# Reordering three engines where attention fills: the last Q product, its store, and two copies

### What is the reference?

```python
q = layernorm(x) @ W_q;  k, v = split(ctx @ W_kv)
attn = softmax((q @ k.T + position_bias) / DH**-0.5)    # per head
x = x + tanh(g_xattn) * ((attn @ v) @ W_proj)
h = relu(layernorm(x) @ W1[e] + b1[e])                  # e: the batch's expert
x = x + tanh(g_ffn) * (h @ W2[e] + b2[e])
```

### Which lines change?

On ScalarE in group 1 the last `take_hi` goes behind the copy of tile 2, and the store goes into group 2, behind the copies of tiles 7 to 9 and an exponential. In group 2 the copy of the first half of tile 5 goes ahead of the exponential of tile 11. On VectorE in group 1 the copy of the first half of tile 3 goes ahead of the bias addition of tile 10, and the last `take_lo` goes to the end of the group. Nothing changes on TensorE, GpSimd and SyncE.

```diff
                 for g in range(B):
                     t = NQ * g
-                    for j in range(t - 9, t - 4):
+                    for j in range(t - 9, t - 5):
                         late_exponent(h, j)
-                    copy_half(h, h3, t - 11, 0)
+                    if h == 0 and g == 2:
+
+                        copy_half(h, h3, t - 11, 0)
+                        late_exponent(h, t - 5)
+                    else:
+                        late_exponent(h, t - 5)
+                        copy_half(h, h3, t - 11, 0)
                     late_exponent(h, t - 4)
                     take_output(h, g - 3)
                     copy_half(h, h3, t - 9, 0)
...
                     copy_half(h, h3, t - 7, 0)
                     copy_half(h, h3, t - 7, 1)
                     late_exponent(h, t - 3)
+                    if h == 0 and g == 2:
+                        store(q_scr, NT - 1, B - 1, HB - 1, CT - 1, 2 * CT - 1)
                     if h == 0 and g == 1:
                         exponent(0, NQ - 1)
+                    copy_half(h, h3, t - 6, 1)
+                    if h == 0 and g == 1:
 
                         take_hi(NT - 1, OUTS - 1, 2 * CT - 1)
-                    copy_half(h, h3, t - 6, 1)
                     late_exponent(h, t - 2)
-                    if h == 0 and g == 1:
-                        store(q_scr, NT - 1, B - 1, HB - 1, CT - 1, 2 * CT - 1)
...
                     copy_half(h, h3, t - 6, 0)
-                    for j in range(t + 1, t + 3):
-                        if not (seam and j < NQ):
-                            add_bias(h, j)
                     if h == 0 and g == 1:
 
-                        take_lo(NT - 1, OUTS - 1, 2 * CT - 1)
-                    copy_half(h, h3, t - 5, 0)
+                        add_bias(h, t + 1)
+                        copy_half(h, h3, t - 5, 0)
+                        add_bias(h, t + 2)
+                    else:
+                        for j in range(t + 1, t + 3):
+                            if not (seam and j < NQ):
+                                add_bias(h, j)
+                        copy_half(h, h3, t - 5, 0)
                     copy_half(h, h3, t - 5, 1)
...
                     copy_half(h, h3, t - 2, 1)
+                    if h == 0 and g == 1:
+
+                        take_lo(NT - 1, OUTS - 1, 2 * CT - 1)
```

### What did one profiled run look like?

The page is one execution under the profiler, slowest core; times in us unless marked ns, Lnnn a source line. Parts: engine busy times, 40 slices in busy tenths (PEclk is TensorE's granted clock), DMA queues, the critical chain, the costliest instruction groups (busy, mean ns, idle before and its releaser), DMA issues.

```text
span 2006.5 us, 37498 instructions
## 1 busy us (share of the span) xinstructions
PE 1995.6 (99%) x13956; PEld 1595.9 (80%) x13956; DVE 1567.5 (78%) x2524; ACT 1292.0 (64%) x2327; POOL 993.4 (50%) x995
## 2 busy tenths in 40 slices
PE   9999999999999999999999999999999999999999
PEld 8888877777777777777777777888888888888887
DVE  6454559999999999999999996677766766767773
ACT  3323259999999999999999996664434443433441
POOL 1121227777777777778777786552311312311220
PEclk9999999999999999999999999999999999999999
DMA  8666578545556656555655544883253253234223
GB/s 300 224 211 219 196 249 223 167 123 162 166 155 178 179 130 164 148 167 162 189 153 133 158 133 117 270 295 112 64 195 104 66 177 100 84 126 153 95 63 116
DMA packets 150884, 322.31 MB, mean 161 GB/s; under 512 B 15538, under 2 KB 48306, under 8 KB 149170
## 3 DMA queue, kind: packets, MB, share of 16 engines
q1 hardware_dynamic: 119378, 262.25, 44.6%
q10 hardware_dynamic: 31328, 57.68, 7.8%
HBM read 246.47 MB, written 73.40 MB: 159 GB/s over the span
## 4 chain that ended last, share of the span: by engine, by line
PE 96%; ACT 1%; DVE 1%; issue 1%; DMA 1%; SPq 0%; ACTq 0%; DVEq 0%; POOL 0%; POOLq 0%
PE bank L1535 23%; PE bank L1726 17%; PE bank L1702 14%; PE bank L1420 13%; PE bank L1436 12%; PE bank L1553 12%; PE bank L1619 3%; PE bank L1478 1%; PE bank L1638 1%; DMA y<-y_scr 1%; PE bank L1453 1%; DVE h_sum L1322 0%; PE bank L1444 0%; ACT xs L690 0%; SPq L411 0%
## 5 line engine op out<-in xcount | busy, mean ns | idle before, releaser
L1083 DVE CUSTOM_DVE_ANT_0 xs<-bank,bias_sb 128x1024 f32<-128x1024 f32 x512 | 609.6, 1220 | 30.6 <-PE bank L1436 30.2
L690 ACT ACTIVATE xs<-xs,exp_bias 128x1024 f32<-128x1024 f32 x512 | 582.3, 1143 | 11.4 <-DVE exp_bias L1083 9.1
L571 POOL TENSOR_SCALAR xs<-xs,inv_sum 128x1024 f32<-128x1024 f32 x512 | 569.7, 1127 | 25.2
L1535 PEld LDWEIGHTS bank<-ident,xs 128*128 128x128 f32 x4096 | 467.7, 140 | 101.1 <-issue 44.3
L1535 PE MATMUL bank<-ident,xs 128*128 128x128 f32 x4096 | 536.3, 274 | 3.3 <-ACT probsT L654 1.7
L1145 DVE COPY probsT<-bank 128x512 f32<-128x512 f32 x512 | 334.4, 684 | 20.4 <-PE bank L1535 20.4
L1436 PE MATMUL bank<-pack 128*128 128x512 f32 x1024 | 347.5, 430 | 0.1
L654 ACT ACTIVATE probsT<-bank 128x512 f32<-128x512 f32 x512 | 289.9, 594 | 75.2 <-PE bank L1535 66.7
L567 POOL TENSOR_TENSOR inv_sum<-row_sum,minus_one 128x2 f32<-128x2 f32 x256 | 178.9, 699 | 218.3 <-ACT xs L690 218.3
L1553 PE MATMUL bank<-probsT,v_sb 128*32 128x256 f32 x4096 | 247.3, 382 | 0.0
L605 POOL TENSOR_TENSOR w_sum<-w_raw,w_sum 128x256 f32<-128x256 f32 x32 | 38.7, 1209 | 321.6 <-DVE wb_lo L1239 320.3
(11 more groups left out here) (152 smaller groups left out, 3116.4 us busy)
## 6 DMA issues: line engine op xcount, KB each, us to landing
bias_sb<-bias SPq DMA_DIRECT2D x128, 512.0 KB, 5.7
pack<-q_scr SPq DMA_DIRECT2D x128, 256.0 KB, 5.8
pack<-k_scr SPq DMA_DIRECT2D x128, 256.0 KB, 6.4
w_raw<-W SPq DMA_DIRECT2D x128, 256.0 KB, 2.8
k_scr<-qk_out ACTq DMA_DIRECT2D x32, 512.0 KB, 3.7
q_scr<-qk_out ACTq DMA_DIRECT2D x32, 512.0 KB, 7.7
w_raw<-W1c SPq DMA_DIRECT2D x32, 512.0 KB, 3.6
xin<-x SPq DMA_DIRECT2D x8, 1024.0 KB, 7.5
```

Source lines behind the costliest of these rows:

```text
L571: pool.tensor_scalar(xs[:, k, :], xs[:, k, :], inv_sum[:, k:k + 1], 0.0, ALU.mult, ALU.add).then_inc(normalised, 1)
L690: act.activation(xs[:, i, :], xs[:, i, :], ACT.Exp, bias=exp_bias[:, i:i + 1], scale=-1.0, accum_out=row_sum[:, i:i + 1]).then_inc(exp_rea ...
L1083: dve.tensor_tensor_reduce(out=xs[:, j % NX, :], in0=scores_bank(j), in1=bias_sb[:, qt, :], scale=-INV_SCALE, scalar=3.4e38, op0=ALU.add, ...
L1535: last = pe.transpose(bank[:, pT_bank(h3, j, half), k * P:(k + 1) * P], xs[:, j % NX, kt * P:(kt + 1) * P], ident[:, :])
```

### How fast was the old version?

| | us |
|---|---|
| median of 3 runs | 2009.02 (2008.24 to 2009.05) |
| profiled execution, its span | 2008.51, 2006.5 |
| TensorE (PE) busy | 1995.6 (99%) |
| VectorE (DVE) busy | 1567.5 (78%) |
| ScalarE (ACT) busy | 1292.0 (64%) |
| GpSimd (POOL) busy | 993.4 (50%) |

### What was expected?

TensorE, busy without a break after the first head's attention starts, was taken as the bound; VectorE coming 0.27 us earlier plus some 0.25 us of TensorE slack gave 0.5 us gained, carried to the end: 2008.5 us, range 2007.0 to 2009.8.

### Did it help?

Run time stayed within half a per cent, up by 0.18%.

| | before | changed |
|---|---|---|
| median of 17 runs, us | 2008.68 (2007.85 to 2009.86) | 2012.5 (2009.7 to 2014.14) |
| span of the profiled execution, us | 2006.5 | 2009.8 |
| granted clock, mean | 1.000 | 0.999 |

The ratio of the changed kernel to the kernel before is 1.0018, with a 95% interval of 1.0012 to 1.0025. The kernel is slower by 3.8 us in the medians. The range of the prediction ended at 2009.8.

What follows compares the result with a forecast made beforehand.

Steps and rivals of the forecast that it cites:

- The gain of the reordering: Where the first head's attention starts: of 3.3 us TensorE idle time, 0.5 us gained; other holes reopen as scores awaiting bias additions.
- The last batch's operands being in time: Store at about 306.5 us, its four loads landed by about 318, before scores at 318.5: off the path by under 1 us.
- From there TensorE is the bound and carries the 0.5 us to the end: From the scores of tile 18, at about 306.5 us, TensorE bounds the kernel and keeps the 0.5 us gained.
- The rival named: Store and last batch's loads take 2 us longer, TensorE waits 1.5 us: 2010.0 us; no chance of its own given.

### Why was the prediction wrong?

**The main cause of the measured outcome** is a backlog of loads. The store of the last Q product, issued 10 us later, holds back the whole queue of loads behind it, and the second head's first bias lands 2.4 us after VectorE could have used it. TensorE then waits 2.05 us, and its granted clock falls behind that wait. With the store alone made late the kernel took 2012.22 us; with the two copies alone moved it took 2008.43; and the changed kernel with one 1 MB load taken out of the way took 2008.21, against 2008.62 for the kernel before in the same runs. The changed kernel itself took 2012.5.

**The gain of the reordering was forecast nearly at its size, and in part by another path.** The claim was that of 3.3 us in which TensorE is idle where attention fills only 0.5 us come back, since VectorE works without a break there and loses no work, and TensorE's idle times would open again elsewhere. From the block of 12 transposes at 287.13 us (287.31 after) to the one at 332.60 (332.38) it is 45.47 us before and 45.07 after: 0.40 us gained. With the copies alone moved it was 45.21 us, a gain of 0.26, and with the store alone made late 45.19, a gain of 0.28. The two big idle times and a small one turned into five small ones, all waits for VectorE, 2.15 us in sum. But they were to be waits of scores for bias additions, and only 0.51 us were; the other 1.64 us were waits of transposes for VectorE's copies.

**The last batch's operands being in time was right.** The store was expected at about 306.5 us and the four loads that wait for it to land by 318. The store was issued at 305.12, the loads from 308.53 us, landing 3.5 to 5.4 us after each issue, and the scores that read them started at 318.79 with no wait.

**The step that failed is "From there TensorE is the bound and carries the 0.5 us to the end".** TensorE was not the bound to the end. The prediction looked only at the four loads that wait for the store. SyncE issues all loads in one order, and a wait at its head moves what stands behind it: the projection weights by 10.0 us, the second head's first operands by 10 us. TensorE waited for none of these. But together with the loads behind them they are 6.7 MB that start at 308.5 us instead of 298.5, and the second head's first biases are at their end. The landing of these biases took 14.4 us instead of 5.7, though their issue was only 1.7 us later. The sum had no term for this.

**The clock is the second part of the loss, which nothing in the sum stood for either.** The granted clock is 1.00 up to the wait. The windows view of the changed kernel shows it behind the wait (the third number from the end; the first behind the comma is TensorE's busy time):

```profile
336.00:338.00 2.00, 0.12 (x1) 0.00 (x0) 1.12 (x1) 2.00 (x5) 1.27 (x2) 1.00 1.06 408
338.00:340.00 2.00, 1.83 (x10) 1.18 (x14) 1.86 (x5) 2.00 (x5) 2.00 (x3) 0.71 1.03 419
340.00:342.00 2.00, 2.00 (x24) 0.98 (x20) 1.84 (x3) 2.00 (x5) 1.90 (x3) 0.50 1.05 416
342.00:344.00 2.00, 2.00 (x23) 1.41 (x16) 0.55 (x1) 0.70 (x2) 1.90 (x3) 0.94 1.00 401
344.00:346.00 2.00, 2.00 (x16) 1.73 (x15) 2.00 (x4) 0.00 (x0) 1.63 (x2) 1.00 1.07 297
```

TensorE was busy for 0.12 of the 2 us from 336 to 338, and from 340 to 342 it ran at 0.50, which is 1.2 GHz. From the four transposes behind the wait to the next block of 12 it took 4.02 us, against 2.39 in the kernel before: about 1.6 of the 3.9 us that this execution lost here. The Trainium skill's page "TensorE: Matmul & The Clock Gate", section "What's actually happening", says that the default state is throttled and that activity releases the throttle; the trace agrees with it here, with 1.00 before the wait, 0.50 behind it and 1.00 again once TensorE had been working.

The fall seems not to come in every execution. Of the 17 of the changed kernel, 15 have a mean granted clock of 0.998 or 0.999 and took 2011.44 to 2014.14 us; two have 1.000 and took 2009.7 and 2010.42, which is 1.0 and 1.7 us over the median of the kernel before. These are means over the whole execution, and 4 of 27 executions of the kernel before read 0.999 too, so where the clock fell is shown only for the profiled one.

**The rival named was of the right family, with the wrong load.** It gave 2010.0 us if the store or the four loads that wait for it ran into other transfers and TensorE waited for them. They did not; the second head's biases, at the end of the same queue, did, and the time came out 2.5 us higher.

The sum for the profiled execution is thus: 0.4 us gained in the fill, 2.3 us lost to the wait (by the start of the transposes behind it; the idle time itself is 2.05 us) and 1.6 us to the clock, a net loss of 3.5 us. The spans of the two profiled executions differ by 3.3 us, the medians by 3.8.

### What carries over to other kernels?

When an instruction that releases the head of an in-order load queue is moved, follow the whole queue behind it, not only the loads that depend on it: add up the bytes from the new start to each load with a deadline, at the rate that the trace shows for that stretch, and compare with its first use. Moving one transfer ahead of another in a full queue handed the wait to the next one here: with the biases put first the third bias was late instead of the first (2014.35 us). Taking a megabyte that nobody needs yet out of the stretch cured it (2008.21 us). An idle time of TensorE of 2 us in an otherwise full stretch can cost nearly twice its length (3.9 us here), since the clock may fall behind it. It need not: behind a wait of 1.89 us in the kernel with the biases put first the granted clock stayed at 1.00.

### What did the runs show of the hardware that was not expected?

Two loads of 0.52 MB took 5.7, 12.0 or 14.4 us from issue to landing (the kernel before; the changed kernel with the weights loaded later; the changed kernel), by what was in flight ahead of them, while the DMA share from 322 to 335 us read 0.64 in the first and 1.04 in the last two. The Trainium skill's page "DMA: Bandwidth & Descriptors", section "Queues, rings and completion order", says that each DMA engine drains a whole packet from one queue row before it goes to the next; no run here shows that. Its section "Two DMAs through the same engine are not ordered" says that descriptors within one queue of an engine start in order. The run with the biases put first agrees with this: with four `pack` loads fewer ahead of them they took 10.3 to 11.6 us.

The rate isn't one number: in the changed kernel, with the DMA engines full, it was 234 GB/s from 322 to 335 us and 408 to 419 GB/s from 336 to 340, when the biases of the second head were moving. The backlog lasted as long as it did because the bytes ahead of the biases, most of them `pack` loads, moved at the lower rate; why they do was not tried.
